# K-transposed times x per batch in place of V per token, with all K tiles ahead of the feed-forward stage

### What does this kernel compute?

```python
def _L0_attn_ref(X, W_in, b_in, W_out, b_out):
    ...
    QKV = jnp.einsum('bsd,ed->bse', X, W_in) + b_in
    Q, K, V = jnp.split(QKV, 3, axis=-1)
    ...
    Q = rope(Q, rot_dim)
    K = rope(K, rot_dim)
    A = jnp.sum(feature_map(K) * V, axis=-2)      # feature_map divides by the row's norm
    Y = A[:, None, :] * Q
    Y = jnp.einsum('bsd,ed->bse', Y, W_out) + b_out
    return Y + X
...
def _L0_ffn_ref(x, gate_w, up_w, down_w, gate_scale, up_scale, down_scale):
    # _quantized_matmul: weights rounded to float8_e4m3fn, product times scale
    gate = jax.nn.silu(_quantized_matmul(x, gate_w, gate_scale))
    up = _quantized_matmul(x, up_w, up_scale)
    fuse = gate * up
    return _quantized_matmul(fuse, down_w, down_scale)
xn = _layernorm(x, axis=-1)
s = _L0_attn_ref(xn, ...)
g = _silu(_L0_ffn_ref(xn, ...))
x = x + s * g
```

### Which lines change?

V is no longer computed. Since A[d] is the sum over tokens of khat[t,d] * (xn[t] . Wv[d] + bv[d]), it equals the sum over e of G[d,e] * Wv[d,e], with G = khat^T xn (512 x 512 per batch), plus bv[d] times the token sum of khat[d]. The PE accumulates G in four PSUM banks over the 8 tiles of a batch, 12 matmuls per tile (the count that V took). For that ScalarE and VectorE make the two f16 halves of the normalised, rotated K tile, VectorE keeps the token sum that POOL kept, and per batch VectorE multiplies the four banks by Wv with a row sum.

All 16 K tiles now run first, with G three tiles behind; normalised x is kept turned for all four chunks; the queries of chunk j+1 run before down of chunk j. Rounding is spread: 12 blocks in the K stage, 4 behind it, 13 in chunk 0's gate and up, 7 after. x tiles 0 and 1 load first, and K's weights in four pieces; V's weights load as they are, without a split. POOL rotates K with two multiplies of 128x256 in place of four of 128x128.

```diff
-ROUND_KV = [0, 2, 0, 2, 2, 2, 2, 2]
-ROUND_GU = [2, 2, 2, 2, 2, 2, 2, 0, 2, 0, 0, 0]
-ROUND_Q = [2, 2, 2, 2]
...
+PIECES = [("k", 0), ("g", 0), ("u", 0), ("q", 0), ("g", 1), ("u", 1), ("g", 2), ("u", 2),
+          ("d", 0), ("d", 1), ("d", 2), ("o", 0)]
...
+NX = 8
+NKH = 4
+LAG = 3
+
+ROUND_K = [0, 0] + [1] * 12 + [0, 0]
+ROUND_POST = [4]
+ROUND_GU = [2] + [1] * 11
+ROUND_Q = [1] * KC
+ROUND_END = [3]
+ROUND = ROUND_K + ROUND_POST + ROUND_GU + ROUND_Q + ROUND_END
...
+RING_A = [("k", 0, t) for t in range(NT)] + [("q", 0, m) for m in range(KC)]
...
+            load_x(0)
+            load_x(1)
+            for k in range(KC):
+                sp.dma_start(raw[:, 0, k, :], raw_source(("k", 0))[:, k, :]).then_inc(k_landed[k], 16)
+            load_x(2)
...
+            load_piece(("g", 0))
+            sp.dma_start(cost, cos_t).then_inc(table_t_landed, 16)
+            sp.dma_start(sint, sin_t).then_inc(table_t_landed, 16)
+            load_x(4)
+            load_x(5)
...
-                for a in range(2):
-                    done(pool.tensor_tensor(kcos[:, a, :], k[:, a, :], c, ALU.mult))
-                    n = done(pool.tensor_tensor(ksin[:, a, :], k[:, a, :], s, ALU.mult))
-                norm_k(t)
+                c = cost[:, t % TPB:t % TPB + 1, :].broadcast_to([P, 2, HALF])
+                s = sint[:, t % TPB:t % TPB + 1, :].broadcast_to([P, 2, HALF])
+                done(pool.tensor_tensor(rot[:, 0, :, :], k, c, ALU.mult))
+                n = done(pool.tensor_tensor(rot[:, 1, :, :], k, s, ALU.mult))
...
-            def add_kv(t):
-                pool.wait_ge(kv_ready, t + 1)
-                if t % TPB == 0:
-                    if t:
-                        pool.wait_ge(sum_full, SUMS.index("t0") + 1)
-                    pool.tensor_copy(kv_sum[:, :], kk[:, t % NK, :]).then_inc(kv_added, 1)
-                else:
-                    pool.wait_ge(kv_added, t)
-                    pool.tensor_tensor(kv_sum[:, :], kv_sum[:, :], kk[:, t % NK, :], ALU.add).then_inc(kv_added, 1)
-
...
+            for t in range(TPC):
+                rsqrt_var(t)
+            for t in range(NT):
+                if t + TPC < NT:
+                    rsqrt_var(t + TPC)
+                rotate_k(t)
+                if t + LAG < NT and low_by_pool(t + LAG):
+                    xn_low(t + LAG)
+            rotate_q(0)
...
+            def k_high(t):
+                act.wait_ge(k_rotated, 2 * (t + 1))
+                act.wait_ge(krn_ready, t + 1)
+                if t >= NKH:
+                    act.wait_ge(gram_full, KC * (t - NKH + 1))
+                nc.scalar.activation(k_hl[:, t % NKH, 0, :], kk[:, t % NK, :], ACT.Copy, scale=krn[:, t:t + 1])\
+                    .then_inc(k_hi_ready, 1)
+
...
+            for t in range(NT):
+                if t + LAG < NT:
+                    xn_high(t + LAG)
+                if t:
+                    k_high(t - 1)
+                square_k(t)
+                if t + 2 < NT:
+                    evacuate_turned(t + 2)
+                scale_up(blocks_of(UP, t))
+                if 7 <= t < 7 + KC:
+                    sum_squares("q", t - 7)
+                if t in (13, 14):
+                    weight_high("q", 2 * (t - 13), 2 * (t - 12))
+            k_high(NT - 1)
+            for m in range(KC):
+                take_q(0, m)
+                scale_up(blocks_of(UP, NT + m))
...
-            def take_v(t):
-                j = t // TPC
-                n = at_b("v", j, t % TPC)
-                dve.wait_ge(b_full, n + 1)
-                if t:
-                    dve.wait_ge(kv_ready, t)
-                dve.scalar_tensor_tensor(vv[:, :], ring_b[n % NB][:, :], inv[:, SC["v"]:SC["v"] + 1],
-                                         bv_row[:, :], ALU.mult, ALU.add).then_inc(v_ready, 1)
-
-            def times_v(t):
-
+            def add_k(t):
+
+                b, k = t // TPB, kk[:, t % NK, :]
+                dve.wait_ge(k_rotated, 2 * (t + 1))
                 dve.wait_ge(krn_ready, t + 1)
-                dve.wait_ge(k_rotated, 2 * (t + 1))
-                dve.wait_ge(v_ready, t + 1)
-                dve.scalar_tensor_tensor(kk[:, t % NK, :], kk[:, t % NK, :], krn[:, t:t + 1], vv[:, :],
-                                         ALU.mult, ALU.mult).then_inc(kv_ready, 1)
-
+                if t % TPB == 0:
+                    dve.tensor_scalar(k_sum[:, b, :], k, krn[:, t:t + 1], None, ALU.mult).then_inc(k_added, 1)
+                else:
+                    dve.wait_ge(k_added, t)
+                    dve.scalar_tensor_tensor(k_sum[:, b, :], k, krn[:, t:t + 1], k_sum[:, b, :], ALU.mult, ALU.add)\
+                        .then_inc(k_added, 1)
+
+            def k_low(t):
+                dve.wait_ge(k_hi_ready, t + 1)
+                dve.scalar_tensor_tensor(k_hl[:, t % NKH, 1, :], kk[:, t % NK, :], krn[:, t:t + 1],
+                                         k_hl[:, t % NKH, 0, :], ALU.mult, ALU.subtract).then_inc(k_lo_ready, 1)
+
+            def take_gram(b):
+
+                if b == 0:
+                    dve.wait_ge(wv_landed, 16)
+                for m in range(KC):
+                    dve.wait_ge(gram_full, KC * ((b + 1) * TPB - 1) + m + 1)
+                    dve.scalar_tensor_tensor(ring_b[m][:, :], ring_b[m][:, :], 1.0, wv[:, m, :], ALU.mult, ALU.mult,
+                                             accum_out=a_raw[:, b, m:m + 1]).then_inc(gram_taken, 1)
+
...
+            for t in range(NT):
+                if t == TPB + LAG:
+                    take_gram(0)
+                if t + LAG < NT:
+                    normalise(t + LAG)
+                take_k(t)
+                if t + TPC < NT:
+                    statistics(t + TPC)
+                if t + LAG < NT and not low_by_pool(t + LAG):
+                    xn_low(t + LAG)
+                if t:
+                    add_k(t - 1)
+                    k_low(t - 1)
+                quantise(blocks_of(ROUND, t))
+                if t == 4:
+                    row_scales()
+                if t == 10:
+                    add_squares("f0")
+                if t == 11:
+                    add_squares("q")
+                if t == 12:
+                    ffn_scale(0)
+                if t == 13:
+                    piece_scale("q")
+                    q_bound()
+                if t in (14, 15):
+                    weight_low("q", 2 * (t - 14), 2 * (t - 13))
+            add_k(NT - 1)
+            k_low(NT - 1)
+            quantise(blocks_of(ROUND, NT))
+            take_gram(1)
+            dve.scalar_tensor_tensor(shift[:, :], mv[:, :, 0], -1.0, rstd[:, :], ALU.mult, ALU.mult)\
+                .then_inc(shift_ready, 1)
...
+            def gram(t):
+                first, end = t % TPB == 0, t % TPB == TPB - 1
+                pe.wait_ge(k_lo_ready, t + 1)
+                pe.wait_ge(k_hi_ready, t + 1)
+                for m in range(KC):
+                    if t == TPB:
+                        pe.wait_ge(gram_taken, m + 1)
+                    hi = k_hl[:, t % NKH, 0, m * P:(m + 1) * P]
+                    lo = k_hl[:, t % NKH, 1, m * P:(m + 1) * P]
+                    products(ring_b[m][:, :], [(hi, xn_hl[:, t % NX, 0, :]), (hi, xn_hl[:, t % NX, 1, :]),
+                                               (lo, xn_hl[:, t % NX, 0, :])], first, end).then_inc(gram_full, 1)
+
...
-            sum_partitions("v")
+            for t in range(NT):
+                k_tile(t)
+                if t + 2 < NT:
+                    transposes(t + 2)
+                if t >= LAG:
+                    gram(t - LAG)
+                if t == 11:
+                    sum_partitions("f0")
+                if t == 12:
+                    sum_partitions("q")
+            for m in range(KC):
+                query(0, m)
+                if m < LAG:
+                    gram(NT - LAG + m)
+            sum_tokens()
             for j in range(NCH):
                 gate_up(j)
...
-                queries(j)
...
+                if j + 1 < NCH:
+                    for m in range(KC):
+                        query(j + 1, m)
                 down(j)
                 output(j)
```

More of the change, by code:

```diff
@@ L44 @@
+NRAW = 3
+NMAGIC = 6
 NK = 3
-NMAGIC = 6
-NRAW = 3
-ROUND_KV = [0, 2, 0, 2, 2, 2, 2, 2]
-ROUND_GU = [2, 2, 2, 2, 2, 2, 2, 0, 2, 0, 0, 0]
-ROUND_Q = [2, 2, 2, 2]
[L53 to L61, removed]
-    n = sum(counts[:step])
-    return n, n + counts[step]
-RING_A = ([("gate", 0, i) for i in range(IB)] + [("q", 0, m) for m in range(KC)]
-          + [("gate", 1, i) for i in range(IB)] + [("q", 1, m) for m in range(KC)])
@@ new lines, with blocks_of @@
+LAG = 3
[5 more added lines that the diff above has]
+ROUND = ROUND_K + ROUND_POST + ROUND_GU + ROUND_Q + ROUND_END
+UP_K = [0] + [1] * 12 + [0, 0, 1]
+UP_POST = [2, 1, 1, 1]
+UP_GU = [1] * 11 + [0]
+UP_Q = [1] * KC
+UP_END = [3]
+UP = UP_K + UP_POST + UP_GU + UP_Q + UP_END
+def blocks_of(counts, step):
+    n = sum(counts[:step])
+    return range(n, n + counts[step])
```

(266 more changed lines are left out.)

711 lines of the change are left out of this document (248 added, 463 removed).

### What did one profiled run look like?

One profiled execution on the slowest core, in us unless ns is written; L12 is line 12 of the kernel. 1 busy time (PEld: TensorE's weight loads), 2 busy tenths in 40 slices (PEclk: granted clock), 3 DMA queues, 4 the chain that ended last, 5 costly groups with the idle time before them and its releaser, 6 DMA issues.

```text
span 467.8 us, 5820 instructions
## 1 busy us (share of the span) xinstructions
PE 434.3 (93%) x2084; PEld 201.2 (43%) x2084; DVE 263.1 (56%) x442; ACT 197.7 (42%) x378; POOL 199.8 (43%) x272
## 2 busy tenths in 40 slices
PE   0599998498999999999999999999999999999995
PEld 0344443144444444444444444444444444444442
DVE  6799988999997656331424366334422444331416
ACT  4867556745958423544410125542121413343510
POOL 6059999432470634205605764204980440004600
PEclk9999999799999999999999999999999999999999
DMA  8950222242412250000007000000000050000002
GB/s 299 317 194 1 92 90 90 105 166 90 181 45 69 66 182 0 1 0 2 24 0 248 0 1 0 1 0 0 1 1 1 0 181 1 1 0 1 1 0 90
DMA packets 15388, 29.74 MB, mean 64 GB/s; under 512 B 1536, under 2 KB 1536, under 8 KB 15360
## 3 DMA queue, kind: packets, MB, share of 16 engines
q1 hardware_dynamic: 15360, 29.38, 18.9%
HBM read 25.18 MB, written 4.19 MB: 63 GB/s over the span
## 4 chain that ended last, share of the span: by engine, by line
PE 71%; POOL 10%; DVE 7%; issue 5%; ACT 4%; DMA 1%; SPq 0%; DVEq 0%; POOLq 0%; ACTq 0%
PE ring_b L1150 30%; PE ring_a L1150 22%; PE ring_b L1207 9%; PE ring_b L1208 9%; POOL kcos L435 2%; POOL ksin L436 2%; DMA raw<-w_in_t 1%; POOL krn L445 1%; POOL kv_sum L458 1%; PE turn L1125 1%; DVE msum L858 1%; DVE wi_lo L798 1%; POOL kv_or_y L439 1%; POOL kv_or_y L440 1%; DVE gate_work L934 1%
## 5 line engine op out<-in xcount | busy, mean ns | idle before, releaser
L1150 PE MATMUL ring_a<-xt_hi,wg 128*128 128x512 f16 x192 | 73.7, 384 | 1.6 <-ACT gate_work L605 1.6
L1150 PE MATMUL ring_a<-xt_lo,wg 128*128 128x512 f16 x192 | 73.8, 384 | 0.0
L1150 PE MATMUL ring_b<-xt_hi,wu 128*128 128x512 f16 x192 | 73.1, 381 | 0.0
L1150 PE MATMUL ring_b<-xt_lo,wu 128*128 128x512 f16 x192 | 73.0, 380 | 0.0
L1208 PE MATMUL ring_b<-wd,fu_lo 128*128 128x512 bf16 x192 | 72.8, 379 | 0.0
L605 ACT ACTIVATE gate_work<-ring_a,ngs 128x512 f32<-128x512 f32 x48 | 32.9, 684 | 94.4 <-PE ring_a L1150 94.4
L1207 PE MATMUL ring_b<-wd,fu_hi 128*128 128x512 bf16 x192 | 72.8, 379 | 0.0
L940 DVE TENSOR_TENSOR fu_lo<-gate_work,fu_hi 128x512 f16<-128x512 f32 x36 | 24.9, 692 | 68.1 <-ACT fu_hi L611 68.1
L1150 PE MATMUL ring_b<-wi_hi,xt_hi 128*128 128x512 f16 x128 | 49.5, 387 | 0.3 <-DVE kv_or_y L884 0.3
L1150 PE MATMUL ring_b<-wi_lo,xt_hi 128*128 128x512 f16 x128 | 49.5, 387 | 0.0
L1150 PE MATMUL ring_b<-wi_hi,xt_lo 128*128 128x512 f16 x128 | 49.5, 387 | 0.0
(11 more groups left out here) (128 smaller groups left out, 755.4 us busy)
## 6 DMA issues: line engine op xcount, KB each, us to landing
x_in<-x SPq DMA_DIRECT2D x16, 256.0 KB, 3.6
raw<-x SPq DMA_DIRECT2D x16, 256.0 KB, 3.0
out<-yy SPq DMA_DIRECT2D x16, 256.0 KB, 2.1
raw<-w_in_t SPq DMA_DIRECT2D x3, 1024.0 KB, 6.6
raw<-gate_w SPq DMA_DIRECT2D x3, 1024.0 KB, 5.9
raw<-up_w SPq DMA_DIRECT2D x3, 1024.0 KB, 5.3
raw<-down_w SPq DMA_DIRECT2D x3, 1024.0 KB, 5.4
raw<-w_out_t SPq DMA_DIRECT2D x1, 1024.0 KB, 5.0
```

The costliest lines, as they stand in the source:

```text
L1150: last = pe.matmul(dst, lhs, rhs, start=start and n == 0, stop=stop and n == len(terms) - 1)
```

### What were the times without the change?

| | us |
|---|---|
| median of 3 executions | 468.8 |
| lowest, highest | 468.08, 469.41 |
| the profiled execution's own time | 469.43 |
| its span | 467.8 |
| PE busy | 434.3 (93%) |
| DVE busy | 263.1 (56%) |
| POOL busy | 199.8 (43%) |
| ACT busy | 197.7 (42%) |

### What was expected?

The prediction took the PE to bound most of the kernel, VectorE the K tiles. Queries start at 117 us; 340 of matmuls, 4 of stalls, 5 of tail and 1.3 outside the span give 467, overlap and less stall 464; range 453 to 477.

### Faster or slower?

Change in run time: +3.4%.

| | before | after |
|---|---|---|
| median of four executions, us | 468.7 | 485.7 |
| lowest, highest | 468.08, 469.41 | 483.32, 486.31 |
| profiled execution: span | 467.8 | 481.5 |
| PE busy | 434.3 | 437.3 |
| DVE busy | 263.1 | 264.2 |

After to before is 1.0342, 95% interval 1.0322 to 1.0362: slower. No engine has much more to do, and POOL has less. The time went into waits.

What follows compares the result with a forecast made beforehand.

Steps and rivals of the forecast that it cites:

- G takes as many matmuls as V did: Whole kernel: G replaces V at equal matmul count, so the PE's 415 us of streaming stay.
- K's weights come about 9 us earlier: Kernel start: K weights no longer queue behind V's, putting the first K tile at 14 us, about 9 earlier.
- the 16 tiles take 100 us at 6.3 us each: K stage: VectorE paces tiles near 6.3 us; tiles, scales and first G eviction end at 100 us, queries start at 117.
- less stall in gate and up and an overlap of queries bring 3 us back: After the K stage: queries overlapping the last tiles and less gate and up stall bring 467 to 464 us.
- The way to the other side that was named: K stage: two-input VectorE operations beside POOL all cost 1.47 us, tiles 7.3, stage 16 us more, time 480; slower 0.30.

### Why was the prediction wrong?

The forecast was 464 us, 453 to 477; the kernel took 485.7. The main cause: the change gathers all 16 K tiles and the normalisation of x in one stage ahead of everything else, and there a ring of waits through VectorE, POOL and the PE, and behind tile 8 VectorE's own list, pace the PE. From the first split weights to the first query block the stage took 114.6 us, 16.5 to 131.07, where the prediction had 100, so that the queries start at 131.07 and not at 117; the PE streams 348 matmuls in it, 75 us. With the ring broken and no operation left out, the kernel took 476.2 to 478.0 us in place of 485.7. In the kernel before, half of the K and V tiles came later, four ahead of chunk 2's gate and up and four behind it, with x already normalised and turned beside earlier work. There the PE ran without a gap; the second four fill all but some 2 us of this row (busy us of PE, PEld, DVE, ACT, POOL, then PEclk, DMA share, GB/s):

```profile
315.00:338.00 23.00, 23.00 (x109) 10.40 (x107) 9.57 (x14) 4.73 (x11) 14.80 (x30) 1.00 0.00 1
```

The prediction's steps, one by one:

- That G takes as many matmuls as V did, so the PE's streaming stays 415 us: right. PE busy went from 434.3 to 437.3.
- That K's weights come about 9 us earlier: nearly. VectorE's taking of the first K tile out of PSUM (its eviction) moved from 28.2 to 20.5 us, 7.7 earlier.
- That the 16 tiles take 100 us at 6.3 us each, paced by VectorE's work, with POOL nearly as full: this step failed; the stage took 114.6 us. VectorE's work was sized nearly right, 96.6 us busy in the stage (the rounding's passes cost about 1 us, not 0.77), and POOL was less full than thought, 77%; the waits between engines weren't counted. With POOL's six low halves of x moved to VectorE, tiles 5 to 9 came every 6.12 us, close to the 6.3 forecast, though tiles 2 to 14 still took 7.1 on average. As the kernel stands, tiles 2 to 8 came in pairs of 14.5 to 16.6 us, because each engine runs its own order: POOL rotates K before it makes the low half, the PE holds the next K tile behind the transposes that need it and behind G, and VectorE needs that K tile to go on. Breaking this ring left no work out and gave 9.5 us (low halves on VectorE: 476.2), 7.7 us (POOL's order turned round: 478.0) or 8.4 us (G before the transposes: 477.3). The prediction added up busy time per engine and had no line for the way from one engine to the next and back.
- Behind tile 8 of the 16 the edits that break the ring gain next to nothing: VectorE's order and amount of work count there. With POOL's low halves moved, the PE waited 5.5 us at a sum until VectorE had emptied the one before; putting that sum one tile later gave 4.1 us (476.2 to 472.1). Leaving out the token sum, 0.86 us per tile, gave 10.0 us in the kernel as it stands and 7.5 us with the low halves moved (476.2 to 468.7).
- That less stall in gate and up and an overlap of queries bring 3 us back, after 349 us from the first query to the end: not so. From the first query block the kernel ran 350.4 us, where these terms gave 346. The first block alone took 4.45 us instead of 2.59, behind an idle of 2.7 us.
- The way to the other side that was named, two-input VectorE operations at 1.47 us each beside POOL, had nearly the right time (480) and mostly another mechanism: the token sum took 0.86 us on average, and VectorE was still idle for a sixth of the stage, 17.9 of 114.5 us.

How much of the 17 us is what: the ring is 7.7 to 9.5 us of it between the medians, of which the traces show 5.1 to 8.0 by the first query block. With the low halves moved the kernel still stood at 1.0129 of before, and that rest hangs on VectorE in two ways: with the one sum a tile later and no work left out, 1.0059; with the token sum gone instead, 0.9978, level with before, though such a kernel no longer adds the bias of V rightly. The two weren't tried together, so their gains can't be added. That VectorE's and POOL's work would again cost nothing if K tiles were spread into later gate and up stages wasn't tried; it rests on the trace of the kernel before alone.

### What carries over to other kernels?

When work moves from a stage that the PE fills to one that it doesn't, price the stage by its longest ring through the engines' program orders (who waits for what, in which order each engine does it) as well as by the busiest engine: here no engine was over 87% busy in any 20 us from 40 to 100, and such a ring was the pace up to tile 8. Look in each in-order program for what a late item holds up behind it; reordering two lines gave 8 us of the 17 here. Less work on an engine need not show in the time: POOL lost 24 us of work here (199.8 to 175.5) and the kernel became slower. And when one wait is removed, the next one shows: with the ring broken, the PE's wait at a sum grew from 1.7 us to between 5.1 and 6.0.

### What did the runs show of the hardware?

VectorE operations on SBUF tensors took longer in some places and K's eviction, which reads PSUM, did not: it ran 737 to 751 ns in all 16 tiles, while the token sum ran 739 to 1644 ns and the normalisation 530 to 1369 ns. With POOL's low halves gone the normalisation's mean from 20 to 120 us fell from 842 to 610 ns, but that of the rounding's first pass, with two SBUF inputs, rose from 949 to 1172. The Trainium skill, "GPSIMD Engine Reference", section Specifications, says that GpSimd shares its SBUF interfaces with VectorE and contends with VectorE operations that have two SBUF inputs or use a two-port mode; the trace agrees in kind for the token sum, which has two SBUF inputs, and for the eviction, which has one. That POOL is what slowed these operations wasn't shown, and less work on POOL didn't shorten all of them.

The PE's waits cost twice, by the idle time and by the slower clock behind it: a G tile (12 matmuls) behind 3.5 us of idleness took 4.44 us, against 2.75 for one that followed without a wait, at a granted clock of 0.72 from 68 to 74 us and 0.57 from 131 to 135, between the levels of 1.2 and 2.4 GHz; from 131.6 to 134.6, behind 2.7 us of idleness, it was 0.50, the lower level. Four blocks of 12 matmuls, at 39.10, 69.78, 100.25 and 131.07 us, took 4.28 to 4.45 us in place of 2.59, by these figures an estimated 6.9 us together; the clock wasn't tested apart from the waits. The Trainium skill, "TensorE: Matmul & The Clock Gate", section "HAM oscillation — how this bites in real kernels", describes this for waits on loads: a loop that waits in each turn starts each turn at the low clock. Here the wait was for another engine.
